# K and V of the first eight token chunks: four chunks side by side, one quarter of the contraction at a time

**Trace summary.** The page is one execution under the profiler, slowest core; times in us unless marked ns, Lnnn a source line. Parts: engine busy times, 40 slices in busy tenths (PEclk is TensorE's granted clock), DMA queues, the critical chain, the costliest instruction groups (busy, mean ns, idle before and its releaser), DMA issues.

```text
span 2496.2 us, 31950 instructions; the slowest of 8 cores (2480.4 to 2496.2 us)
## 1 busy us (share of the span) xinstructions
PE 2406.0 (96%) x11300; PEld 1094.4 (44%) x11300; DVE 1246.5 (50%) x1395; ACT 725.6 (29%) x1109; POOL 551.4 (22%) x419
## 2 busy tenths in 40 slices
PE   4999999999999999999999999799999999799997
PEld 1444444444444444444444444344444444344443
DVE  1222344445567777777788886375747211200021
ACT  0233477743323666666433333000000000000000
POOL 3000000004336334344343433011212000100000
PEclk9999999999999999999999999899999999899999
DMA  9994688696655887787544446976848577522253
GB/s 159 217 239 153 157 203 204 165 268 241 232 223 181 265 263 254 258 265 265 188 144 165 160 144 234 327 243 216 277 151 287 180 254 238 173 68 68 85 194 118
DMA packets 106955, 507.01 MB, mean 203 GB/s; under 512 B 12976, under 2 KB 12976, under 8 KB 69808
## 3 DMA queue, kind: packets, MB, share of 16 engines
q1 hardware_dynamic: 50400, 323.55, 38.9%
q0 software_dynamic: 27600, 124.80, 19.1%
q10 hardware_dynamic: 28800, 56.64, 7.3%
HBM read 444.11 MB, written 98.57 MB: 217 GB/s over the span
## 4 chain that ended last, share of the span: by engine, by line
PE 87%; DMA 10%; DVE 2%; issue 1%; POOL 0%; ACT 0%; SPq 0%; DVEq 0%; POOLq 0%; ACTq 0%
PE PB L767 29%; PE PB L856 25%; PE PB L694 8%; PE PB L731 8%; PE PB L870 4%; PE PB L668 4%; PE PB L658 4%; PE PB L758 2%; DMA MA<-w2h 2%; DMA out<-MA 2%; DMA R<-woh 2%; DMA RW<-wvh 2%; DMA zs<-MC 1%; DMA MC<-x1s 1%; DMA hd<-R 1%
## 5 line engine op out<-in xcount | busy, mean ns | idle before, releaser
L856 PE MATMUL PB<-R 128*128 128x512 fp8e4 x2576 | 572.2, 385 | 34.2 <-DVE MC L1098 17.9
L767 PE MATMUL PB<-R,RW 128*128 128x512 bf16 x2400 | 537.6, 379 | 0.0
L856 PEld LDWEIGHTS PB<-R 128*128 128x128 bf16 x2576 | 254.6, 99 | 350.5 <-issue 55.4
L767 PEld LDWEIGHTS PB<-R,RW 128*128 128x128 fp8e4 x2400 | 234.7, 98 | 283.0
L579 POOL TENSOR_TENSOR RW<-MC 128x1024 fp8e4<-128x1024 fp8e4 x120 | 244.1, 2066 | 283.1 <-DVE MC L963 283.1
L1098 DVE TENSOR_TENSOR MC<-PB,MC 128x512 f32<-128x512 f32 x56 | 38.4, 685 | 404.6 <-PE PB L856 243.9
L694 PE MATMUL PB<-R,MB 128*128 128x512 bf16 x1024 | 231.1, 379 | 0.0
L767 PE MATMUL PB<-R,MC 128*128 128x512 bf16 x960 | 226.8, 379 | 0.0
L856 PE MATMUL PB<-R,RW 128*128 128x512 fp8e4 x784 | 170.4, 379 | 0.0
L960 DVE TENSOR_SCALAR MB<-MA,thr 128x2048 fp8e4<-128x2048 f32 x102 | 137.8, 1351 | 54.6 <-DMA MA<-w2h 40.9
L963 DVE SCALAR_TENSOR_TENSOR MC<-MA,thr,MB 128x2048 fp8e4<-128x2048 f32 x64 | 158.3, 2473 | 7.0 <-DVE MB L960 0.5
(11 more groups left out here) (134 smaller groups left out, 2525.6 us busy)
## 6 DMA issues: line engine op xcount, KB each, us to landing
MA<-w1h SPq DMA_DIRECT2D x126, 1024.0 KB, 6.5
MB<-w2h SPq DMA_DIRECT2D x108, 512.0 KB, 7.8
MA<-w2h SPq DMA_DIRECT2D x45, 1024.0 KB, 7.8
MC<-w2h SPq DMA_DIRECT2D x19, 1024.0 KB, 7.8
R<-xb POOLq DMA_DIRECT2D x32, 512.0 KB, 78.5
x1s<-R POOLq DMA_DIRECT2D x16, 1024.0 KB, 4.6
hd<-RW ACTq DMA_DIRECT2D x64, 256.0 KB, 4.6
hd<-R ACTq DMA_DIRECT2D x64, 256.0 KB, 4.9
```

Source lines behind the costliest of these rows:

```text
L767: ins = e.matmul(PB[m_bank(u, i)], w[:, dc * 128:(dc + 1) * 128], x[:, dc * 512:(dc + 1) * 512], start=(dc == 0), stop=(dc == 7))
L856: ins = e.matmul(PB[F2_BANK[P][cc]], hid(fc, P)[:, cc * 128:(cc + 1) * 128], w2q_sb(s, g, q)[:, j * 512:(j + 1) * 512], start=(fc == 0), s ...
```

**Old kernel.**

| | before |
|---|---|
| time, median of 3 runs | 2494.3 us (2493.86 to 2610.59) |
| the profiled execution: its own time | 2497.7 us |
| the profiled execution: span of the slowest core (core 6) | 2496.2 us |
| spans of the eight cores | 2480.4 to 2496.2 us |
| PE busy | 2406.0 us (96%) |
| DVE, ACT, POOL busy | 50%, 29%, 22% |
| chain that ended last | PE 87%, DMA 10%, DVE 2%, issue 1% |
| of that chain, PE on the K line (L658) and the V line (L668) | 4% and 4% |
| of that chain, DMA of Wv | 2% |

**Computes.**

```python
k = x @ Wk.T + bk                      # 4 heads x 128
v = x @ Wv.T + bv
sq, sk = elu(q) + 1, elu(k) + 1
kv = einsum('bhsd,bhse->bhde', sk, v)  # sums over all tokens of a sequence
qkv = einsum('bhsd,bhde->bhse', sq, kv)
norm = einsum('bhsd,bhd->bhs', sq, sk.sum(axis=2))
attn = qkv / (norm[..., None] + EPS)
x1 = layernorm(x + attn @ Wo.T)
w1q, w2q = ternary(w1), ternary(w2)    # threshold: 0.7 * mean(abs(w))
h = gelu(x1 @ w1q.T + b1)
out = layernorm(x1 + h @ w2q.T + b2)
```

**Change tried.** The first two blocks (chunks 0 to 7) are worked by quarters: for each quarter of the contraction the four chunks of the block go into four PSUM banks, first K, then V, and the first quarter's work waits until the second has landed. Block 1 of x gets one semaphore per quarter. The products of chunks 0 to 3 stand between the K quarters of block 1, those of chunks 4 to 7 behind the K of chunk 8. For eight chunks K + bias, sk and sv lie in four buffers each, in space of the w1 stages (MA) and of the Wq tiles (MB); the loads that use this space now wait for the eight chunks' products. The 26 w1 tiles of this stage, one behind each of chunks 6 to 31 before, are spread over chunks 8 to 31. From chunk 8 on the order is the one of before.

```diff
--- before.py
+++ after.py
@@ -22,7 +22,7 @@
 NSC = 32
 NCH = 16
 NFC = 64
-W_KV0 = 6
+W_KV0 = 8
 NW_KV = 26
 NW_Q = 32
 NW_WO = 16
@@ -38,8 +38,8 @@
 
 def w_behind_kv(sc):
 
-    a = sc - W_KV0
-    return range(a, a + 1) if 0 <= a < NW_KV else range(0)
+    a, n = sc - W_KV0, NSC - W_KV0
+    return range(NW_KV * a // n, NW_KV * (a + 1) // n) if a >= 0 else range(0)
 
 
 def w_behind_q(n):
@@ -167,15 +167,24 @@
     b8t = mb8[:, 8 * KB:10 * KB]
 
     def kb1(sc):
+        if sc < 8:
+            return maf[:, (sc % 4) * 512:(sc % 4 + 1) * 512]
+        return kb(sc)
+
+    def kb(sc):
         return mbf[:, 3072 + (sc % 2) * 512: 3072 + (sc % 2 + 1) * 512]
 
     def ek(sc):
         return mcf[:, (sc % 2) * 512:(sc % 2 + 1) * 512]
 
     def sk_sb(sc):
+        if sc < 8:
+            return mab[:, 4096 + (sc % 4) * 512: 4096 + (sc % 4 + 1) * 512]
         return mcb[:, 2048 + (sc % 2) * 512: 2048 + (sc % 2 + 1) * 512]
 
     def sv_sb(sc):
+        if sc < 8:
+            return mbb[:, (sc % 4) * 516:(sc % 4 + 1) * 516]
         o = 4096 + (sc % 2) * 516
         return mcb[:, o:o + 516]
 
@@ -188,7 +197,7 @@
     wres = mcf[:, 2752 + NW_ALL:2752 + NW_ALL + NW_COL2]
 
     def eq(n):
-        return kb1(n)
+        return kb(n)
 
     def rn(m):
         return ek(m)
@@ -297,7 +306,7 @@
         return [sem(f"{name}{i}") for i in range(n)]
 
     d_bq, d_b1, d_bk, d_bv, d_b2 = [sem(n) for n in ("d_bq", "d_b1", "d_bk", "d_bv", "d_b2")]
-    d_wk, d_wv, d_x0 = sems("d_wk", 4), sems("d_wv", 4), sems("d_x0_", 4)
+    d_wk, d_wv, d_x0, d_xq = sems("d_wk", 4), sems("d_wv", 4), sems("d_x0_", 4), sems("d_xq", 4)
     d_x = sems("d_x", 8)
     d_st = sems("d_st", 3)
     d_h = sems("d_h", 3)
@@ -405,7 +414,8 @@
         e.dma_start(out=bvbc, in_=bv).then_inc(d_bv, 16)
         e.dma_start(out=bq_sb, in_=bq).then_inc(d_bq, 16)
         e.dma_start(out=b1_sb, in_=b1).then_inc(d_b1, 16)
-        e.wait_ge(t_k, W_KV0 - 1)
+        e.wait_ge(v_sk, 8)
+        e.wait_ge(t_kv, 8)
         def load_hid(P, half, a, b, signal):
             e.wait_ge(d_hs[2 * P + half], n_hs((b - 1) // 2))
             e.dma_start(out=hid_rows(a, b, half),
@@ -531,7 +541,9 @@
                         base=0, channel_multiplier=1).then_inc(p_id)
         for blk in range(1, 8):
             for q in range(4):
-                e.dma_start(out=x_quarter(blk, q), in_=xb[blk, q]).then_inc(d_x[blk], 16)
+                e.dma_start(out=x_quarter(blk, q), in_=xb[blk, q]).then_inc(
+                    d_xq[q] if blk == 1 else d_x[blk], 16)
+        e.wait_ge(t_kv, 8)
         for ic in range(2):
             e.dma_start(out=wq_sb(ic), in_=wqh[ic]).then_inc(d_wq[ic], 16)
         e.wait_ge(v_sv, NSC)
@@ -644,27 +656,52 @@
                                start=(sc == 0), stop=(sc == NSC - 1))
             ins.then_inc(t_kv)
 
-        for sc in range(NSC):
+
+        def quarter(blk, q, w, done):
+            for c in range(4):
+                if q == 0 and w is wv_sb:
+                    e.wait_ge(v_kb, 4 * blk + c + 1)
+                elif q == 0 and blk == 1:
+                    e.wait_ge(v_sv, c + 1)
+                for dc in range(4 * q, 4 * q + 4):
+                    ins = e.matmul(PB[c], x_oth(blk, dc)[:, c * 128:(c + 1) * 128], w(dc),
+                                   start=(dc == 0), stop=(dc == 15))
+                if q == 3:
+                    ins.then_inc(done)
+
+        e.wait_ge(d_wk[1], 16)
+        e.wait_ge(d_x0[1], 16)
+        for q in range(4):
+            e.wait_ge(d_wk[q], 16)
+            e.wait_ge(d_x0[q], 16)
+            quarter(0, q, wk_sb, t_k)
+        for q in range(4):
+            e.wait_ge(d_wv[q], 16)
+            quarter(0, q, wv_sb, t_v)
+        for q in range(4):
+            e.wait_ge(d_xq[q], 16)
+            quarter(1, q, wk_sb, t_k)
+            kv_products(q)
+        for q in range(4):
+            quarter(1, q, wv_sb, t_v)
+
+        for sc in range(8, NSC):
             blk, cc = sc // 4, sc % 4
             xs = x_oth if blk < 4 else x_own
-            if sc >= 2:
+            if sc < 10:
+                e.wait_ge(v_sv, sc - 3)
+            else:
                 e.wait_ge(v_kb, sc - 1)
-            if blk >= 1 and cc == 0:
+            if cc == 0:
                 e.wait_ge(d_x[blk], 64)
             for dc in range(16):
-                if sc == 0 and dc % 4 == 0:
-                    e.wait_ge(d_wk[dc // 4], 16)
-                    e.wait_ge(d_x0[dc // 4], 16)
                 ins = e.matmul(PB[sc % 2], xs(blk % 4, dc)[:, cc * 128:(cc + 1) * 128], wk_sb(dc),
                                start=(dc == 0), stop=(dc == 15))
             ins.then_inc(t_k)
-            if sc >= 1:
-                kv_products(sc - 1)
-            if sc >= 2:
-                e.wait_ge(v_sv, sc - 1)
+            for k in range(4, 8) if sc == 8 else (sc - 1,):
+                kv_products(k)
+            e.wait_ge(v_sv, sc - 1)
             for dc in range(16):
-                if sc == 0 and dc % 4 == 0:
-                    e.wait_ge(d_wv[dc // 4], 16)
                 ins = e.matmul(PB[2 + sc % 2], xs(blk % 4, dc)[:, cc * 128:(cc + 1) * 128], wv_sb(dc),
                                start=(dc == 0), stop=(dc == 15))
             ins.then_inc(t_v)
@@ -879,28 +916,53 @@
         e.memset(c_eps_at, EPS_ATTN).then_inc(v_init)
         e.memset(c_eps_ln, EPS_LN).then_inc(v_init)
         e.memset(ones, 1.0).then_inc(v_init)
-        for sc in range(2):
+        for sc in (0, 1, 2, 3, 8, 9):
             e.memset(sv_sb(sc), 1.0).then_inc(v_init)
         e.wait_ge(d_bk, 16)
         e.tensor_scalar(bk1bc, bk1bc, 1.0, None, ALU.add).then_inc(v_init)
         e.wait_ge(d_bq, 16)
         e.tensor_scalar(bq1_sb, bq_sb, 1.0, None, ALU.add).then_inc(v_init)
-        e.wait_ge(v_init, 8)
+        e.wait_ge(v_init, 12)
         e.wait_ge(d_bv, 16)
         bv3 = bvbc.rearrange("p (h e) -> p h e", h=4)
-        for sc in range(NSC):
+
+        def add_bk(sc, bank):
             e.wait_ge(t_k, sc + 1)
-            if sc >= 2:
+            if 4 <= sc < 8:
+                e.wait_ge(v_sk, sc - 3)
+            elif sc >= 10:
                 e.wait_ge(v_sk, sc - 1)
-            e.tensor_tensor(kb1(sc), PB[sc % 2], bk1bc, ALU.add).then_inc(v_kb)
+            e.tensor_tensor(kb1(sc), PB[bank], bk1bc, ALU.add).then_inc(v_kb)
+
+        def make_sk(sc):
             e.wait_ge(v_kb, sc + 1)
             e.wait_ge(a_e, sc + 1)
-            if sc >= 2:
+            if 4 <= sc < 8:
+                e.wait_ge(t_kv, sc - 3)
+            elif sc >= 10:
                 e.wait_ge(t_kv, sc - 1)
             e.scalar_tensor_tensor(sk_sb(sc), ek(sc), 1.0, kb1(sc), ALU.min, ALU.max).then_inc(v_sk)
+
+        def make_sv(sc, bank):
             e.wait_ge(t_v, sc + 1)
+            if 4 <= sc < 8:
+                e.wait_ge(t_kv, sc - 3)
+            elif sc >= 10:
+                e.wait_ge(t_kv, sc - 1)
             e.tensor_tensor(sv_sb(sc).rearrange("p (h e) -> p h e", h=4)[:, :, 0:128],
-                            PB[2 + sc % 2].rearrange("p (h e) -> p h e", h=4), bv3, ALU.add).then_inc(v_sv)
+                            PB[bank].rearrange("p (h e) -> p h e", h=4), bv3, ALU.add).then_inc(v_sv)
+
+        for b in range(2):
+            for sc in range(4 * b, 4 * b + 4):
+                add_bk(sc, sc % 4)
+            for sc in range(4 * b, 4 * b + 4):
+                make_sk(sc)
+            for sc in range(4 * b, 4 * b + 4):
+                make_sv(sc, sc % 4)
+        for sc in range(8, NSC):
+            add_bk(sc, sc % 2)
+            make_sk(sc)
+            make_sv(sc, 2 + sc % 2)
         e.wait_ge(t_kv, NSC)
         for h in range(4):
             e.tensor_copy(kvsb[:, h * 128:(h + 1) * 128], PB[4 + h][:, 0:128]).then_inc(v_kvev)
```

**Predicted.** The prediction took TensorE as bound first by the arrival of its operands, then by itself. A gain of 18.5 to 19.5 us, less 3 us for late w1 tiles, gave 2478 us, range 2470 to 2490.

**Effect.** Change in run time: -0.47%.

| | before | after |
|---|---|---|
| time, median of 6 runs each | 2518.57 us | 2482.06 us |
| ratio of the runs compared | | 0.9953, 95% interval [0.9937, 0.997] |
| span of the slowest core in the profiled execution | 2496.2 us (core 6) | 2480.3 us (core 4) |
| that execution's own time | 2497.7 us | 2481.86 us |
| spans of the eight cores | 2480.4 to 2496.2 us | 2465.7 to 2480.3 us |

So the ratio is the measure: of 2494.3 us it is a saving of 11.7 us, between 7.5 and 15.7. The first Q matmul starts 11.7 us earlier, so the gain is there when Q begins.

A forecast was written before the change was run, and what follows sets the result against it.

The forecast's parts named there:

- Chunk 8 at 80.5 to 81 us: Start of chunk 8 on TensorE: about 80.5 to 81 us instead of 100.25, three small products (0.7 us) still owed.
- The gain lies on the path and stays: K and V after chunk 8: TensorE at full streaming, later stages mostly TensorE too, so 18.5 to 19.5 us come free.
- Three us given back to late w1 tiles: ScalarE wants the first w1 tile right behind chunk 8, without lead; late tiles cost 0 to 8 us, 3 taken.
- How they would be late: While x loads share the queues: about 7.9 us a tile against 7.14 a chunk; ten or so chunks lose up to 0.75 each.
- The way to the other side: w1 loads in K and V: a tile costs its median 9.8 us for twelve chunks, 32 us lost, about 2507 us total.

**Why the prediction was right in its mechanism and off in one term.**

The main cause of the measured outcome, 0.9953 of the time before, is that TensorE no longer waits for each quarter of Wk, x and Wv with work for one chunk (128 tokens) only: every quarter that lands now serves four chunks, TensorE runs almost without a stop from 22.1 us, and the K of chunk 8 starts at 79.8 us instead of 99.5 (means of the cores). With only the first four chunks worked so, it starts at 89.1. Of these 19.7 us only 11.7 reach the Q stage and the end. 0.7 is for products moved behind chunk 8; the other 7.3 are lost to ScalarE, which sums the absolute values of a w1 tile behind each chunk's exponential and waited for tiles. With the tiles moved behind later chunks, and nothing else altered, Q starts 19.1 us earlier than before the change and the ratio is 0.9922.

- **Chunk 8 at 80.5 to 81 us.** Right in the number: 80.74 on the slowest core, 79.0 to 80.8 over the cores. The sum was 21.62 us for the second quarter's landing plus eight chunks of 7.14 plus a slow start of 1.6 or more, on the ground that a step of 16 matmuls, 3.45 us, is about the spacing of the quarters. That ground is wrong for the quarters of Wk and x, which landed 5.6 and 6.5 us apart before the change (21.62, 27.19, 33.70). The sum held because TensorE began with two quarters in hand and its first 48 matmuls took 12.45 us, 2.1 more than at the streaming rate, so that the fourth quarter, used at 34.91, was missed by 0.35 us only. That was in part luck. Without the wait for the second quarter TensorE stopped before the third and the fourth (2.40 and 0.67 us on one core).
- **The gain lies on the path and stays.** Right: the first Q matmul is 11.7 us earlier and the ratio gives 11.7 us. With the tiles later it was 19.1 us and 0.78% of the time.
- **Three us given back to late w1 tiles.** This is the step that failed, a term mis-sized: 7.2 us on the slowest core (1.97 behind the first tile, 5.20 behind the two-tile chunk), 7.3 as the mean of the cores, inside the 0 to 8 that the prediction allowed for it but over twice the 3 that it took. So the forecast saving of 16 us was 11.7 in the ratio; 2478 us was forecast, 2482 measured. In a second measurement of the change on another chip the term was 5.1 us.
- **How they would be late.** The prediction saw that ScalarE works in order and that the first tile has no lead. It then spread the loss over ten chunks as a tile slower than a chunk, 7.9 us against 7.14; no row gave the 7.9. The tiles came every 6.8 us, so single tiles lost nothing after the first. It did not see that the new spread, 26 tiles over 24 chunks, puts two tiles behind chunk 19, while x still loads. With the two second tiles moved to chunks 27 and 29 no wait was left there and Q started at 255.7 us; with two tiles behind chunk 13 as well Q started 5.5 us later than with the change on the same chip.
- **The way to the other side**, a tile of 9.8 us for twelve chunks, did not occur. 9.8 us is the time from issue to landing with two loads in flight, not the spacing of tiles, and only the spacing sets a pace.

What stays open: how the loss divides between the first tile and the two-tile chunk, which differed between the measurements (2.5 and 4.8 us, then 3.9 and 1.2, means of the cores), as x landed earlier in the second; whether w1 loads that start before 85.4 us, from space of their own, would spare the first wait, which no run tried; and what the first four chunks by quarters alone are worth in the measured time, where the interval spans from 0.33% faster to 0.37% slower.

**What to carry to other kernels.**

When several operands arrive in pieces, let each piece feed several independent accumulations (here four, in four PSUM banks): the engine then has more work for each piece and little of the waiting is left. Read the spacing of the pieces from a trace before counting on more: here it was 5.6 and 6.5 us for the first pieces, against a step of 3.45. When a stage is pulled forward, look at what an in-order engine beside it does for another purpose: side work that used to find its data there may now wait, and hold up the main chain. Compare the supply's spacing (not its latency) with the pace of the loop, and put doubled side work where the transfers have gone quiet.

**What the runs showed of the hardware.**

**Two queues on the same engines.** While x comes on one queue (q0) and w1 on another (q1), the DMA engines are full by the profile's count: the shares sum to 101%. The queues of the changed kernel from 80 to 110 us (packets, MB, share of 16 engines):

```profile
q0 software_dynamic: 925, 3.37, 69.5%
q1 hardware_dynamic: 434, 3.17, 31.8%
```

A w1 tile came every 6.8 us then, and every 5.2 to 5.4 us right after x had ended (179.23, 184.65, 189.87). The Trainium skill, "DMA: Bandwidth & Descriptors", section "Queues, rings and completion order", says that each DMA engine takes the queues that have work in turn, a packet at a time; two queues that both progress, from 85.4 us to about 178, agree with it, but the order of packets is in no row here.

**A short wait can cost more than itself.** TensorE's windows in the changed kernel (us from:to, length, PE busy and matmuls, granted clock, DMA share, GB/s):

```profile
176.00:180.00 4.00, 3.88 (x18) 1.00 1.04 271
180.00:182.00 2.00, 0.00 (x0) 1.00 0.75 238
182.00:184.00 2.00, 0.54 (x5) 0.77 0.88 229
184.00:186.00 2.00, 2.00 (x7) 0.50 0.96 303
186.00:188.00 2.00, 2.00 (x10) 0.88 0.16 61
188.00:190.00 2.00, 2.00 (x11) 1.00 0.53 158
```

After an idle stretch of 3.58 us the granted clock fell to 0.50, 1.2 of 2.4 GHz, and the V of that chunk took 4.92 us instead of 3.62. After the wait of 1.81 us at 99 us it stayed at 1.00 and V took 3.62. The length of the wait alone does not tell: on core 5 of the same execution V took 5.18 us after a wait of 2.34 us, and 3.62 after one of 3.17. The Trainium skill, "TensorE: Matmul & The Clock Gate", section "Part 1: The HAM clock gate (the "warmup" mystery)", says that the activity gate has two ratios only, half and full; the 0.50 and 1.00 here agree, and the values between fit stretches with both.

**The granted clock does not show the first slow matmuls.** The same view at the start of TensorE's work: 5 matmuls in 2 us at a granted clock of 1.00, and 11 in the 2 us from 26 us on, at 1.00 too. What made the first ones slow is in no row.

```profile
22.00:24.00 2.00, 1.90 (x5) 1.00 1.10 180
26.00:28.00 2.00, 2.00 (x11) 1.00 1.04 172
```
